# The opening of a language-model tower kernel: two batches normalised in quarters on VectorE, gathers first, expert load later, first scores ahead of the fourth block

## The diff under test

The two opening iterations become one, -1, with a table of its own (T_OPEN, MAX_OPEN) for batch 0. GpSimd issues all gathers of batches 0 and 1 ahead of its steps, with four powers among them. VectorE normalises batches 0 and 1 in quarters of four tiles (mean, difference, square, variance and product), and does the rotation of batch 0. Three blocks of batch 0 are turned and 12 pieces done before the first scores; the fourth block's transpose, and the other 28 pieces, come in steps 0 to 9 of iteration 0. Batch 1's quarters are normalised in steps 1 to 10 of iteration 0. The experts are loaded in four DMAs at steps 5 to 8 of iteration 0, their biases at step 9, and VectorE prepares them in steps 10 to 19 there. From batch 2 on, the normalisation stays in its place.

```diff
-T_FIRST = sorted([e for e in T_EVENTS if e[2] != "mT"] + [(14, 1, "mT", 0), (17, 1, "mT", 1)])
+T_OPEN = [(0, 0, "xT", 0), (1, 0, "proj", 0), (2, 0, "qkT", 0), (3, 0, "xT", 1), (4, 0, "proj", 1), (5, 0, "qkT", 1),
+          (6, 0, "xT", 2), (7, 0, "proj", 2), (8, 0, "qkT", 2), (9, 0, "mT", 0), (9, 1, "xT", 3), (10, 1, "proj", 3),
+          (11, 0, "mT", 1), (NS, 0, "qkT", 3), (NS + 4, 1, "mT", 2), (NS + 9, 1, "mT", 3)]
+NORM_AT, ROWS_AT = (1, 4, 6, 8), (3, 5, 8, 10)
...
-MAX_FIRST = {12: 2, 13: 2, 15: 4, 16: 4, 17: 3, 18: 3, 19: 4}
-GATHER_FIRST = [0, 1, 0, 0, 0, 1, 2, 3, 1, 1, 2, 1, 1, 1, 2, 0, 0, 0, 0, 0]
+MAX_OPEN = {8: 4, 9: 4, 10: 4, NS: 3, NS + 1: 3, NS + 2: 3, NS + 3: 3,
+            NS + 4: 2, NS + 5: 3, NS + 6: 3, NS + 7: 3, NS + 8: 3, NS + 9: 2}
...
-            for b in range(-2, BATCH + 1):
+            for b in range(-1, BATCH + 1):
...
-                if s == 0 and is_it(b, -1):
-                    sp.wait_ge(gathered0, 16 * TILES // 2)
-                    sp.wait_ge(*rows_in(0))
-                    sp.dma_start(experts[:, 0:N_EXPERTS, 0:2 * HID], wr).then_inc(load2, 16)
+                if is_it(b, 0) and 5 <= s < 9:
+                    e = slice(4 * (s - 5), 4 * (s - 5) + 4)
+                    sp.dma_start(experts[:, e, 0:2 * HID], wr[:, e, :]).then_inc(load2, 16)
+                if is_it(b, 0) and s == 9:
                     sp.dma_start(experts[:, 0:N_EXPERTS, 2 * HID:EW], brt).then_inc(load2, 16)
...
+                pool.wait_ge(rows_ready, 1)
+                nc.gpsimd.tensor_tensor(gate[:, :], gate[:, :], gate[:, :], ALU.mult)
+                for t in range(10):
+                    gather(0, t)
+                first_deviation(0, 0)
+                for t in range(10, 13):
+                    gather(0, t)
+                first_deviation(0, 1)
+                for t in range(13, TILES):
+                    gather(0, t)
+                first_deviation(0, 2)
+                for t in range(3):
+                    gather(1, t)
+                first_deviation(0, 3)
+                for t in range(3, TILES):
+                    gather(1, t)
...
+            def first_deviation(nb, c):
+
+                st, tiles = stat[0], slice(TPB * c, TPB * c + TPB)
+                pool.wait_ge(first_var, 4 * nb + c + 1)
+                nc.gpsimd.tensor_tensor(st[:, 5, tiles], st[:, 4, tiles], lnc[:, 2:3].broadcast_to([P, TPB]),
+                                        ALU.pow).then_inc(first_rstd, 1)
...
+                if b == 0 and s in ROWS_AT:
+                    first_deviation(1, ROWS_AT.index(s))
...
-                    if k == "proj" and ev == s and prepares:
+                    if k == "proj" and nb > 0:
...
-                if s == NS - 1 and is_it(b, 0):
+                if s == 0 and is_it(b, 1):
                     pe.wait_ge(ready, 4)
                 if s == 0 and is_it(b, 0):
-                    pe.wait_ge(m_free, sum(MAX_FIRST.values()))
+                    pe.wait_ge(m_free, NM_OPEN - 2)
...
                 if part == 0:
-                    dve.wait_ge(load2, 16 * 8)
+                    dve.wait_ge(load2, 16 * 11)
...
+            def first_norm(nb, c):
+
+                v, st, tiles, wide = nc.vector, stat[0], slice(TPB * c, TPB * c + TPB), [P, TPB, D]
+                rows = G[nb][:, tiles, :]
+                dve.wait_ge(rows_q[nb][c], 16 * TPB)
+                v.tensor_reduce(st[:, 0, tiles], rows, AX.X, ALU.add)
+                v.drain()
+                v.tensor_scalar(st[:, 1, tiles], st[:, 0, tiles], 1.0 / D, None, ALU.mult)
+                v.drain()
+                v.tensor_tensor(xn[0][:, tiles, :], rows, st[:, 1, tiles].unsqueeze(2).broadcast_to(wide), ALU.subtract)
+                v.drain()
+                v.tensor_tensor(xn[1][:, tiles, :], xn[0][:, tiles, :], xn[0][:, tiles, :], ALU.mult)
+                v.drain()
+                v.tensor_reduce(st[:, 2, tiles], xn[1][:, tiles, :], AX.X, ALU.add)
+                v.drain()
+                v.tensor_scalar(st[:, 4, tiles], st[:, 2, tiles], 1.0 / D, EPS, ALU.mult, ALU.add).then_inc(first_var, 1)
+
+            def first_rows(nb, c):
+
+                tiles = slice(TPB * c, TPB * c + TPB)
+                dve.wait_ge(first_rstd, 4 * nb + c + 1)
+                nc.vector.tensor_tensor(X[nb][:, tiles, 0:D - 1], xn[0][:, tiles, 0:D - 1],
+                                        stat[0][:, 5, tiles].unsqueeze(2).broadcast_to([P, TPB, D - 1]),
+                                        ALU.mult).then_inc(first_x, 1)
+
+            def first_rope(c):
+
+                v = nc.vector
+                dve.wait_ge(t_free, t_before("proj", c, 0)[0] + 1)
...
-                if is_it(b, 0) and 4 <= s <= 13:
-                    mlp_weights(s - 4)
+                if is_it(b, 0) and s >= 10:
+                    mlp_weights(s - 10)
+                if is_it(b, -1):
+                    if s == 0:
+                        first_norm(0, 0)
+                        first_rows(0, 0)
+                        first_norm(0, 1)
+                    if s == 2:
+                        first_rope(0)
+                        first_rows(0, 1)
+                    if s == 3:
+                        first_norm(0, 2)
+                    if s == 5:
+                        first_rope(1)
+                        first_rows(0, 2)
+                    if s == 7:
+                        first_norm(0, 3)
+                        first_rope(2)
+                    if s == 9:
+                        first_rows(0, 3)
+                if is_it(b, 0):
+                    if s == 0:
+                        first_rope(3)
+                    if s in ROWS_AT:
+                        first_rows(1, ROWS_AT.index(s))
+                    if s in NORM_AT:
+                        first_norm(1, NORM_AT.index(s))
```

More of the change, by code:

```diff
@@ L100, with max_table @@
           NS + 2: 2, NS + 3: 1, NS + 4: 2, NS + 5: 2, NS + 6: 2, NS + 7: 3, NS + 8: 3, NS + 9: 1}
-assert sum(MAX_AT.values()) == NM
-MAX_FIRST = {12: 2, 13: 2, 15: 4, 16: 4, 17: 3, 18: 3, 19: 4}
-assert sum(MAX_FIRST.values()) == sum(n for s, n in MAX_AT.items() if s < NS)
-GATHER_FIRST = [0, 1, 0, 0, 0, 1, 2, 3, 1, 1, 2, 1, 1, 1, 2, 0, 0, 0, 0, 0]
-assert len(GATHER_FIRST) == NS and sum(GATHER_FIRST) == TILES
+MAX_OPEN = {8: 4, 9: 4, 10: 4, NS: 3, NS + 1: 3, NS + 2: 3, NS + 3: 3,
+            NS + 4: 2, NS + 5: 3, NS + 6: 3, NS + 7: 3, NS + 8: 3, NS + 9: 2}
+assert all(sum(table.values()) == NM for table in (MAX_AT, MAX_OPEN))
+NM_OPEN = sum(n for s, n in MAX_OPEN.items() if s < NS)
+def max_table(nb):
+    return MAX_OPEN if nb == 0 else MAX_AT
 F_EVENTS = sorted(
@@ L204, in tower_kernel @@
         rows_ready = sem("rows_ready")
-        gathered0 = sem("gathered0")
+        rows_q = [[sem(f"rows{n}{c}") for c in range(BLOCKS)] for n in range(2)]
+        first_var, first_rstd, first_x = sem("first_var"), sem("first_rstd"), sem("first_x")
         gathered = [sem(f"gathered{n + 1}") for n in range(2)]
@@ L244, in rows_in, with t_before, t_events, opens @@
         def rows_in(nb):
-            return gathered[nb % 2], 256 * (nb // 2 + 1) - (0 if nb % 2 else 128)
+            return gathered[nb % 2], 256 * (nb // 2)
         def due(n):
             return n > 0
[L252 to L278, removed]
+        def t_before(k, c, nb, skip=0):
+            now = T_ALL[:max(T_INDEX[k, c, nb] - skip, 0)]
+            low = sum(1 for e in now if e[5] == "qkT")
+            return len(now) - low, low
+        def t_events(b, s, point=None):
+            return [(k, c, nb) for it, s_, pt, _, nb, k, c in T_ALL if (it, s_) == (b, s) and point in (None, pt)]
+        def opens(k, c, nb):
+            return T_INDEX[k, c, nb] < OPENING
         def t_bank(k, c, nb):
-            if nb == 0 and (k, c) not in T_TAIL and t_at(k, c, 0) % 2:
-                return F
-            return T
+            return F if opens(k, c, nb) and T_INDEX[k, c, nb] % 2 else T
         def is_last(it):
@@ L324, in borrowed, with max_bank @@
             return todo[:(len(todo) + 1) // 2] if len(todo) > 1 else []
[L327 to L333, removed]
+        first_banks = [S[1][:, 0:QB], S[1][:, QB:2 * QB], M[:, :], S[0][:, 0:QB], S[0][:, QB:2 * QB]]
+        def max_bank(n, nb, b, s):
+            if b == -1:
                 return first_banks[n % 5]
[L335 to L338, removed]
+            taken = [(x, xb) for x, xb, _ in borrowed(b, s)]
+            if (n, nb) in taken:
+                m = taken.index((n, nb))
+                return S[(s + 1) % 2][:, QB * m:QB * m + QB]
+            return M[:, :]
+        in_m = [NM * nb + n for b in range(BATCH) for s in range(NS) for n, nb, _ in pieces(b, s)
+                if (n, nb) not in [(x, xb) for x, xb, _ in borrowed(b, s)]]
         def cut_at(b, s):
@@ L348, in tower_kernel, with normalised @@
         HALF = [slice(0, TILES // 2), slice(TILES // 2, TILES)]
+        def normalised(b, s, stage):
+            nb = b + 1 if stage == "x" else b + 2
```

(141 more changed lines are left out.)

99 lines of the change are left out of this document (46 added, 53 removed).

## What the kernel has to compute

```python
h = table[:, 192:256][ids]                       # gather: 8 x 2048 rows of 64
x = layernorm(h)
c_q, c_kv = x @ Wq_comp, x @ Wkv_comp
q = concat(c_q @ Wqc, rope(c_q @ Wqr))           # 48 + 16 columns
k = concat(c_kv @ Wkc, rope(c_kv @ Wkr))
v = c_kv @ Wv
h = h + softmax(causal(q @ k.T / 8)) @ v
y = relu(layernorm(h) @ Wi.T + bi)
for l in range(2):                               # expert chosen per 256 tokens
    y = relu(y @ Ws[l] + bs[l] + y @ Wr[l, route].T + br[l, route] + y)
out = h + y @ Wo.T + bo
```

## Where the time went without the edit

| what | before |
|---|---|
| time, median of 3 runs | 684.64 us (683.46 to 684.76) |
| profiled execution, time | 683.09 us |
| its span | 681.4 us |
| mean granted TensorE clock | 0.982 of full speed |
| TensorE busy (matmul) | 596.9 us, 88% |
| VectorE busy | 339.6 us, 50% |
| ScalarE busy | 337.1 us, 49% |
| GpSimd busy | 337.7 us, 50% |
| moved by DMA | 50.16 MB |

### Its profile

One profiled execution on the slowest core, in us unless ns is written; L12 is line 12 of the kernel. 1 busy time (PEld: TensorE's weight loads), 2 busy tenths in 40 slices (PEclk: granted clock), 3 DMA queues, 4 the chain that ended last, 5 costly groups with the idle time before them and its releaser, 6 DMA issues.

```text
span 681.4 us, 9210 instructions
## 1 busy us (share of the span) xinstructions
PE 596.9 (88%) x2926; PEld 379.1 (56%) x2926; DVE 339.6 (50%) x740; ACT 337.1 (49%) x544; POOL 337.7 (50%) x440
## 2 busy tenths in 40 slices
PE   0125699989999999999999999999999999999937
PEld 0114354546566656665666566655766666655526
DVE  2125566666345744566356635574457534661140
ACT  5012243435665556545664565455654565446525
POOL 5657464367824685267535872578434430231120
PEclk9999599999999999999999999999999999999979
DMA  7476114412442045213541235205520352101021
GB/s 83 17 181 150 42 13 99 113 27 41 105 132 65 9 118 146 62 16 71 157 92 20 55 96 148 43 10 134 134 63 2 85 140 70 32 8 46 18 70 31
DMA packets 52673, 50.16 MB, mean 74 GB/s; under 512 B 26066, under 2 KB 37138, under 8 KB 52626
## 3 DMA queue, kind: packets, MB, share of 16 engines
q1 hardware_dynamic: 48530, 45.37, 24.3%
q0 software_dynamic: 4096, 4.20, 7.9%
HBM read 7.47 MB, written 4.19 MB: 17 GB/s over the span
## 4 chain that ended last, share of the span: by engine, by line
PE 78%; issue 7%; POOL 7%; DVE 5%; ACT 1%; POOLq 0%; DVEq 0%; DMA 0%
PE Y L691 19%; PE S L672 10%; PE S L673 9%; PE M L749 8%; PE F L781 7%; POOL G L536 5%; PE S L749 4%; PE T L718 4%; PE F L761 4%; PE F L786 3%; PE T L723 2%; PE F L769 2%; DVE pm L941 1%; PE F L772 1%; PE S L781 1%
## 5 line engine op out<-in xcount | busy, mean ns | idle before, releaser
L576 ACT ACTIVATE prob<-S 128x1024 f32<-128x1024 f32 (+2 forms) x160 | 143.3, 896 | 136.9 <-PE S L673 135.1
L691 PE MATMUL Y<-prob,X 128*64 128x512 f32 (+3 forms) x640 | 158.7, 553 | 0.0
L536 POOL DMA_INDIRECT G<-in_table,rows_all x128 | 126.5, 988 | 29.0 <-issue 23.6
L672 PE MATMUL S<-Q,K 128*128 128x512 f32 (+1 forms) x320 | 128.7, 406 | 6.8 <-DVE pm L941 5.6
L673 PE MATMUL S<-Q,K 128*128 128x512 f32 (+1 forms) x320 | 116.6, 369 | 0.0
L941 DVE TENSOR_REDUCE pm<-M 128x1 f32<-128x512 f32 x93 | 64.2, 690 | 69.8 <-PE M L749 69.2
L473 POOL TENSOR_TENSOR stat<-stat,lnc 128x16 f32<-128x16 f32 (+1 forms) x54 | 55.3, 1025 | 76.3 <-DVE stat L920 27.1
L941 DVE TENSOR_REDUCE pm<-S 128x1 f32<-128x512 f32 x99 | 67.2, 688 | 38.3 <-PE S L749 38.0
L672 PEld LDWEIGHTS S<-Q,K 128*128 128x128 f32 x320 | 61.0, 191 | 28.0 <-issue 10.3
L749 PEld LDWEIGHTS M<-K,Q 128*128 128x128 f32 x148 | 28.1, 190 | 84.5 <-issue 42.2
L749 PE MATMUL M<-K,Q 128*128 128x512 f32 (+2 forms) x148 | 70.7, 477 | 0.8 <-DVE pm L941 0.8
(11 more groups left out here) (137 smaller groups left out, 810.5 us busy)
## 6 DMA issues: line engine op xcount, KB each, us to landing
K<-QKh SPq DMA_DIRECT2D x64, 128.0 KB
Q<-QKh SPq DMA_DIRECT2D x64, 128.0 KB
wexp<-experts SPq DMA_DIRECT2D x60, 129.0 KB, 2.4
K<-QKl SPq DMA_DIRECT2D x32, 128.0 KB
Q<-QKl SPq DMA_DIRECT2D x32, 128.0 KB
H<-G SPq DMA_DIRECT2D x8, 512.0 KB
out<-O SPq DMA_DIRECT2D x32, 128.0 KB, 2.0
G<-in_table,rows_all POOLq DMA_INDIRECT x128, 3.4
```

The costliest lines, as they stand in the source:

```text
L536: nc.gpsimd.indirect_dma_start(out=G[par][:, t, :], out_offset=None, in_=table_rows, in_offset=bass.IndirectOffsetOnAxis(ap=rows_all[:, TI ...
L576: nc.scalar.activation(prob[s % PBUF][:, first:end], S[s % 2][:, first:end], ACT.Exp).then_inc(p_ready, 1)
L672: nc.tensor.matmul(dst, K1[par][:, ks], Q1[par][:, qs], start=True, stop=False)
L691: ins = nc.tensor.matmul(Y[D * half:D * half + D, q0:q0 + w], X[par][:, part[0], :], prob[s % PBUF][:, col:col + w], start=first and not ( ...
```

## Forecast, written ahead of the run

The prediction took TensorE to bound the kernel once the scores run, so an earlier start passes to the end: 32 - 6 - 5 = 21 us gained, giving 663 us, between 652 and 674.

## Measured

The kernel now needs 2.5% less time.

The changed kernel takes 667.11 us (median of 4 runs, 665.57 to 668.73) against 684.05 us before (4 runs): a ratio of 0.9753, with a 95% interval of 0.9734 to 0.9773. The profiled execution took 667.13 us, its span is 665.4 us.

What follows compares the result with a forecast made beforehand.

Steps and rivals of the forecast that it cites:

- The earlier start: Opening, up to batch 0's first scores: they begin near 47 us in place of 78.93 us, 32 us earlier.
- The two waits before: Old opening: second half's deviation on GpSimd stands still 6.57 us; first copy of K queues 7.15 us behind the expert load.
- Work moved behind the start: After the first scores: 10 maxima and one block's transposes move there, costing about 6 us of TensorE.
- New stalls: Iteration 0: VectorE's crowded quarters and maxima, and its step 10 wait for the expert load, cost 5 us.
- The part of it that was named: Iteration 0, VectorE: batch 1's four quarters (about 12 us) beside 28 maxima in ten steps (about 18 us); within the 5 us.
- The other place that was named: Iteration 0, step 10: VectorE waits for the whole expert load; counted within the 5 us of new stalls.
- The way to the other side: Iteration 0, step 10: late load and biases hold VectorE, batch 1's work over 20 us; about 690 us; slower given 0.03.

## Looking back

### Why the prediction came out right, and which of its terms was off

**The cause of the gain.** The changed kernel is 17 us faster (667.11 against 684.05 us) because TensorE's first scores begin at 46.1 us in place of 78.9 us, less 16.8 us that the first attention iteration takes longer. The start moved because two things that held it side by side were both taken away: GpSimd's row of gathers, drains and rotations, and the expert load in the queue ahead of the copies of K and Q. Neither suffices. With the load put back into the new opening, behind a wait for all rows of batch 0, the kernel took 682.3 us, no gain at all: TensorE stood 20.3 us for copies that were issued behind the load. With the load moved out of the old opening alone it took 680.9 us, 2.2 us less than before, because GpSimd still held the first scores until 74.3 us. With GpSimd's drained three-step deviation put back into the new opening it took 674.8 us, 7.7 us more than the change. The rotation on VectorE and the order of the gathers were not tried by themselves.

**The earlier start (predicted 32 us, from 78.9 to about 47 us): right.** It is 32.8 us, to 46.1 us. The chain is also the one that was built up: ten gathers and a power to 18.4 us (said: 19), about 6.3 us for each of three blocks (said: 6), then twelve maxima and the transpose of the second row of them.

**The two waits before (a 6.6 us stop on GpSimd, 7.15 us of the copy in the queue): read from the right rows, but not two separate prices.** They overlapped. Most of the stop was the load's doing: with the load away it was 2.5 us. And the load's price depends on what stands beside it: 2.2 us in the old opening, 15 us in the new one (682.3 against 667.1 us), since the shorter GpSimd chain no longer hides it (the 15 us include the wait for all rows of batch 0 that stands ahead of the load).

**Work moved behind the start (predicted 6 us of TensorE): right in number, in part by luck.** TensorE's busy time from the first scores to the first values of batch 1 rose from 65.1 to 71.3 us, 6.25 us. Of this about 4.5 us are the maxima and transposes, which were moved; matmuls that were not moved took longer as well (the values' 22.0 us against 19.8 us), at a mean granted clock of 0.92 against 0.97, which the prediction did not have. And the moved work brings its own idle time along: with the fourth block and the ten maxima put back ahead of the scores the kernel took 665.4 us, no more than the change, because that stretch shrank by 9.2 us while the start came 5.9 us later. So this part of the change gains nothing.

**New stalls (predicted 5 us): the term that was mis-sized; 10.6 us measured.** The idle time of TensorE in that stretch rose from 5.1 to 15.7 us. With 32.8 - 6.25 - 10.6 the sum is 16.0 us, the difference of the spans, where the forecast had 21. The part of it that was named came about as large as it was said: VectorE had the quarters of batch 1 ahead of maxima that TensorE's scores waited for, which gave two stops of 3.3 and 2.2 us, 5.5 us. The first was also there, with 3.0 us, when the load was put back, and was gone when the fourth block was put back ahead, where VectorE took the quarter behind those maxima. What was left out is a stop of 4.5 us at the end of the first attention iteration, 1.3 us before. The last maxima stand there behind VectorE's row sum for batch 2, which two things hold side by side: the small VectorE steps that work out the expert numbers, which the change moved to this place (done at 121.4 us), and ScalarE's squares, which wait for GpSimd's centring (done at 120.9 us). With the small steps moved from step 19 to step 11 the kernel took 667.0 us and the stop was still 4.45 us. With the drained deviation put back, GpSimd's pause ahead of the centring was 0.7 us in place of 4.1 us and the stop 2.0 us. Why that pause grew (it was 1.4 us before) stays open. The remaining 1.9 us of growth are in smaller waits. The other place that was named, step 10 and the late expert load, cost VectorE 0.8 us.

**The way to the other side (VectorE held over 20 us at step 10, 690 us): did not come.** The four loads were issued from 65.6 us on, and VectorE waited 0.8 us for the biases, the last to come.

### What to carry to other kernels

Where several rows of work run side by side up to the first main matmul, one of them taken away shows only the next: two parts of this change tried alone gave 2.2 us and nothing, together with the rest 17 us; so judge such a part inside the whole, by undoing it. An earlier start is worth what it leaves out, not what it puts behind itself: 6.5 us of earlier start, won by moving one normalisation into the next iteration, came back in full. A large load that nobody needs yet does not belong in front of small copies in the same queue, however free the transfers look. And a wait that a view puts down to "issue" is not yet explained: TensorE's 3.3 us stop was VectorE's order of work, seen by laying the two engines' rows side by side.

### What the runs showed of the hardware

The price of a load ahead of small copies was larger than the time that the queue shows. With the expert load put back into the new opening, the first copy sat 7.02 us in SyncE's queue, but a copy issued at 46.9 us, 17 us after the load, still took 11.5 us to land; in the changed kernel the medians of such copies are 3.6 to 3.7 us between 20 and 60 us, and 2.3 to 2.6 us over the whole span. The Trainium skill, "DMA: Bandwidth & Descriptors", section "Queues, rings and completion order", says that what SyncE issues goes to one ring on each DMA engine and is consumed there in ring order; the late landings agree with that. They do not show that order alone makes the price: GpSimd's gathers, on a queue of their own, also landed later, 5.9 us against 3.4 us (medians of those issued from 30 to 45 us).

A drain on GpSimd behind gathers is not free. With the drained deviation put back into the new opening it held GpSimd 2.3 to 3.7 us in each of four quarters, behind a multiplication of 0.22 us. In the old opening the second half's took 6.2 to 6.6 us with the expert load issued ahead of it, 2.5 us without. In the kernel before, at 141 us, where the last gather was issued 11 us earlier, the same drain took 0.15 us. But a pause at a drain is not always a gather's: the 4.1 us ahead of the changed kernel's first centring came 4.8 us after the last gather had been issued.

A small VectorE instruction took as long as the GpSimd instruction beside it. In the changed kernel one on 64 numbers took 1.87 us while GpSimd's centring ran from 117.88 us for 1.90 us; with GpSimd idle beside it, in the run in which the small steps for the expert numbers were moved to step 11, the same one took 0.18 us (timelines of the two kernels):

```profile
117.95 1.87 DVE L895 TENSOR_SCALAR route_f<-route_f 1x64 f32<-1x64 f32 x1
```

```profile
94.62 0.18 DVE L897 TENSOR_SCALAR route_f<-route_f 1x64 f32<-1x64 f32 x1
```

The Trainium skill, "SBUF — State Buffer", section "SBUF: two separate sides", says that VectorE, in a two-port mode or with two inputs in SBUF, and GpSimd share one pair of ports, which the instruction that starts first holds to its end while the other is blocked. These two rows agree: GpSimd's began 0.07 us earlier and both ended within 0.1 us. That this VectorE instruction was in such a mode no run here shows.

At its longer stops, or just behind them, TensorE was granted the lower of its two clock levels (1.2 in place of 2.4 GHz) for a while. In the changed kernel the mean granted clock is 0.83 in the stretches that hold the stops of 3.3, 2.2 and 4.5 us, so about a third of each passed at the lower level, and 1.00 in the stretches between them (four of these):

```profile
50.00:60.00 10.00, 6.70 (x25) 3.21 (x23) 6.39 (x16) 2.12 (x3) 7.85 (x10) 0.83 0.48 121
60.00:70.00 10.00, 9.43 (x46) 5.77 (x47) 8.48 (x23) 3.93 (x8) 3.75 (x7) 1.00 0.30 84
70.00:80.00 10.00, 7.44 (x29) 4.50 (x26) 6.23 (x14) 3.76 (x6) 3.79 (x5) 0.83 0.33 90
...
120.00:140.00 20.00, 15.88 (x74) 9.79 (x74) 12.73 (x29) 7.63 (x12) 11.18 (x14) 0.83 0.04 4
```

So a stop can cost more than its length: behind the 4.5 us one the first score matmul took 0.77 us, where it took 0.47 us at the start. Behind the 3.3 us one it still took 0.47 us; there the lower level came after it.
